# Experts stage of a two-layer network: which engine copies the down product out of PSUM

## The chip, the cores and the metric

The kernel runs on one core of a Trainium2 chip. The metric is the device time of one execution in microseconds, taken as the median of three runs; beside it stands one profiled execution, whose trace is read below. TensorE is called PE, VectorE DVE, ScalarE ACT, GpSimd POOL and SyncE SP, as in the profile.

## The reference

The input is 16 sequences of 256 tokens, 256 wide. Four blocks follow each other, each added to its input and layer-normed: a time-mixing block (a recurrence over the tokens), a mixture of experts, an attention block with 16 heads, and a gated network with a Hadamard transform. Only the mixture of experts matters here:

```python
probs = jax.nn.softmax(logits.astype(jnp.float32), axis=-1)
top_vals, top_idx = jax.lax.top_k(probs, K)                    # 4 of 16 experts
...
g = jnp.einsum('nh,ehi->eni', h, w_gate)                        # 256 -> 176
u = jnp.einsum('nh,ehi->eni', h, w_up)
y = jnp.einsum('eni,eih->enh', jax.nn.silu(g) * u, w_down)      # 176 -> 256
routed = jnp.einsum('enh,ne->nh', y, comb)
```

A shared network of the same kind, 704 wide, is added to `routed`.

## The kernel before

The kernel is a chain of stages in one program; each stage is a block with a hand-written instruction list for each engine, and the lists are tied by semaphores. The stage of the change is `expert_stage` (lines 1202 to 1457). An earlier stage has sorted the tokens by expert into slots in DRAM, 128 slots to a tile, so that a tile holds rows of few experts; there are 144 tiles (`SLOT_TILES`), worked off by `Fori` loops of 6 passes of 24 tiles (`BODY`).

For a tile n, the work is this. SP loads its 128 rows from `slots` into one of six buffers (`RING`). PE turns the rows (`turn_x`, L1285, four matmuls against an identity), ACT copies them out of PSUM as fp16 (`copy_x`, L1376), PE multiplies them with the expert's gate and up weights (`gate_up`, six matmuls in split fp16, recorded on lines 113 to 115 of the helper `split_matmul`), ACT takes the silu of the gate half (`silu`, L1382), DVE multiplies it with the up half and the slot's weight (`hidden`, L1424), PE turns the product (`turn_hidden`, L1303), ACT rounds it to fp16 out of PSUM (`split_hi`, L1387), DVE takes the rest (`split_lo`, L1430), PE multiplies with the down weights (`multiply_down`, six matmuls, lines 113 to 115), the 128x256 result is copied from PSUM bank 6 or 7 to `y` in SBUF (`keep`, L1437, on DVE), and POOL adds the rows to one of three accumulators in DRAM with an indirect DMA (L1357). `y` has six buffers (`YRING`), so `keep` of tile n waits, besides for the down product, for the landing of the addition of tile n-6 (semaphores `added`). POOL itself waits ahead of an addition for `y_done` and for the landing of the addition three tiles before, which used the same accumulator.

The lists are software-pipelined by hand. In one pass of the loop body for tile n, the engines do, in this order:

- PE: `turn_x(n+3)`, `gate_up(n+2)`, a register load of a later tile's expert, `turn_hidden(n+1)`, `multiply_down(n)`
- ACT: `silu(n+2)`, `copy_x(n+3)`, `split_hi(n+1)`
- DVE: `weigh(n+3)` (three small instructions, L1412 to L1417), `hidden(n+2)`, `split_lo(n+1)`, `keep(n)`
- POOL: the addition of n; at two of 24 tiles also a part of the next layer's weights is split (L1482, L1484)

DVE's and POOL's lists write out the first 24 tiles in straight line (`body(0, first=True)`) and loop over the other five passes; PE's, ACT's and SP's loop over all six. The straight-line pass is needed by the engine that has `keep`, since the first six tiles have no addition to wait for.

When the last addition has landed, the block ends and the attention stage loads the accumulators from DRAM.

Of the kernel before, what the change touches and what calls it, by code (L numbers as in the profile page):

```python
# [14 lines left out]
ACT = mybir.ActivationFunctionType  # L15
# [7 lines left out]
SEQS, T, H = 16, 256, 256  # L23
# [35 lines left out]
ACCS = 3  # L59
# [1142 lines left out]
def expert_stage(nc, k):  # L1202
# [9 lines left out]
    ITERS = SLOT_TILES // BODY  # L1212
    RING, YRING = LOADS_AHEAD, 2 * ACCS
# [3 lines left out]
    with ExitStack() as ctx:  # L1217
        def sb(name, shape, dt=F32):
            return ctx.enter_context(nc.sbuf_tensor("ex_" + name, shape, dt))

        def sem(name):
            return ctx.enter_context(nc.semaphore("ex_" + name))

        ps = k.ps
# [8 lines left out]
        y = sb("y", [P, YRING, H])  # L1233
# [3 lines left out]
        added = [sem(f"added{c}") for c in range(ACCS)]  # L1237
        prepared, add_waits = sem("prepared"), k.pool_waits
        x_turned, x_copied, up_done, sil_done, hid_done, turned, h_hi, h_lo, down_done, y_done, masked, weighed = (
            Count(sem(n)) for n in ("x_turned", "x_copied", "up_done", "sil_done", "hid_done", "turned",  # L1240
                                    "h_hi", "h_lo", "down_done", "y_done", "masked", "weighed"))
# [3 lines left out]
        def wait(eng, count, n):  # L1245
            eng.wait_ge(count.sem, count.after(n))

        def arrival(i, s):
            return i * (16 * BODY // RING) + 16 * (s // RING + 1)

        def additions(i, s):

            return i * (16 * BODY // ACCS) + 16 * (s // ACCS + 1)

        @block.sync
        def _(sp):
            def load(n, r):
                sp.dma_start(rows[:, r, :], k.d_slots[bass.ds(n * P, P)]).then_inc(loaded[r], 16)

            for r in range(RING):  # L1260
                load(r, r)
            with sp.Fori(0, ITERS) as i:
                for s in range(BODY):
                    n, r = i * BODY + s, s % RING
                    if s % (BODY // PREPS) == 0:
                        prep.load(sp, i * PREPS + s // (BODY // PREPS))
                    wait(sp, x_turned, n)
                    wait(sp, weighed, n)
                    load(n + RING, r)
            for r in range(RING):  # L1270
                sp.wait_ge(loaded[r], 16 * (SLOT_TILES // RING + 1))
# [99 lines left out]
        @block.scalar  # L1371
        def _(act):
            def copy_x(n, par):
                wait(act, x_turned, n)
                wait(act, up_done, n - 2)
                nc.scalar.activation(xt[:, par, :, :, :].rearrange("p a m t -> p (a m t)"), ps[:, par, :],  # L1376
                                     ACT.Copy).then_inc(x_copied.sem, 1)

            def silu(n, par):
                wait(act, up_done, n)  # L1380
                wait(act, hid_done, n - 2)
                nc.scalar.activation(sil[:, par, :], ps[:, 2 + par, 0:I_MOE], ACT.Silu).then_inc(sil_done.sem, 1)  # L1382

            def split_hi(n, par):
                wait(act, turned, n)
                wait(act, down_done, n - 2)
                nc.scalar.activation(hhi[:, par, :], ps[:, 4 + par, 0:EXPERT_BLOCKS * P], ACT.Copy)\  # L1387
                    .then_inc(h_hi.sem, 1)

            for c in (x_copied, sil_done, h_hi):  # L1390
                c.start(act)
            copy_x(0, 0)
            copy_x(1, 1)
            silu(0, 0)
            copy_x(2, 0)
            silu(1, 1)
            split_hi(0, 0)
            with act.Fori(0, ITERS) as i:
                for s in range(BODY):
                    n = i * BODY + s  # L1400
                    silu(n + 2, s % 2)
                    copy_x(n + 3, (s + 3) % 2)
                    split_hi(n + 1, (s + 1) % 2)

        @block.vector
        def _(dve):
            def weigh(n, r, turn, par, s):

                dve.wait_ge(loaded[r], turn)
                here = rows[:, r, H:].bitcast(F32)  # L1410
                wait(dve, weighed, n - 2)
                nc.vector.scalar_tensor_tensor(out=picked[:, par, :], in0=here[:, 1:1 + E],  # L1412
                                               scalar=k.own[:, bass.ds(n, 1)], in1=here[:, 1 + E:],
                                               op0=ALU.is_equal, op1=ALU.mult).then_inc(masked.sem, 1)
                nc.vector.tensor_scalar_max(token[:, s:s + 1], here[:, 0:1], k.own[:, 0:1])
                wait(dve, masked, n)
                nc.vector.tensor_reduce(weight[:, s:s + 1], picked[:, par, :], AX_X, ALU.add)\  # L1417
                    .then_inc(weighed.sem, 1)

            def hidden(n, par, s):  # L1420
                wait(dve, sil_done, n)
                wait(dve, turned, n - 2)
                wait(dve, weighed, n)
                nc.vector.scalar_tensor_tensor(out=hid[:, par, 0:I_MOE], in0=sil[:, par, :],  # L1424
                                               scalar=weight[:, s:s + 1], in1=ps[:, 2 + par, I_MOE:2 * I_MOE],
                                               op0=ALU.mult, op1=ALU.mult).then_inc(hid_done.sem, 1)

            def split_lo(n, par):
                wait(dve, h_hi, n)
                nc.vector.tensor_tensor(hlo[:, par, :], ps[:, 4 + par, 0:EXPERT_BLOCKS * P], hhi[:, par, :],  # L1430
                                        ALU.subtract).then_inc(h_lo.sem, 1)

            def keep(n, i, s, first):
                wait(dve, down_done, n)
                if not (first and s < YRING):
                    dve.wait_ge(added[s % ACCS], additions(i, s) - 16 * (YRING // ACCS))
                nc.vector.tensor_copy(y[:, s % YRING, :], ps[:, 6 + s % 2, 0:H]).then_inc(y_done.sem, 1)  # L1437

            for c in (hid_done, h_lo, y_done, masked, weighed):
                c.start(dve)  # L1440
            for n in range(3):
                weigh(n, n, 16, n % 2, n)
            hidden(0, 0, 0)
            hidden(1, 1, 1)
            split_lo(0, 0)

            def body(i, first=False):
                for s in range(BODY):
                    n = i * BODY + s
                    weigh(n + 3, (s + 3) % RING, arrival(i, s + 3), (s + 3) % 2, (s + 3) % BODY)  # L1450
                    hidden(n + 2, s % 2, (s + 2) % BODY)
                    split_lo(n + 1, (s + 1) % 2)
                    keep(n, i, s, first)

            body(0, first=True)
            with dve.Fori(1, ITERS) as i:
                body(i)


# [826 lines left out]
def build(nc, x, l0, vecs, route, moe, l1, w2, ident, had, att, bias, slots, accs, out):  # L2286
# [5 lines left out]
    with ExitStack() as ctx:  # L2292
        def sb(name, shape, dt=F32):
# [29 lines left out]
        feed_forward_stage(nc, k, "sh_", SH, I_MOE, SHARED_BLOCKS, [w[:, :, E:, :] for w in gate_up],  # L2323
                           [w[:, E * EXPERT_BLOCKS:, :] for w in down], 4, shared=True)
        expert_stage(nc, k)
        attention_stage(nc, k)
        at = C_Q + C_K + C_V + C_O
# [88 lines left out]
```

## Time and profile before

| what | us |
|---|---|
| median of three runs | 1718.93 (1718.85 to 1719.27) |
| the profiled execution's own time | 1720.74 |
| its span, from the first instruction to the last | 1718.9 |
| experts stage, from the first `keep` to the last | 599.3 to 902.2 |

The profiled execution is the one that the rows below come from. Its own time has 1.8 us around the span, and stands 1.8 us above the median of the runs.

### The profile page before, as it was taken

How to read it: one execution, taken by the hardware profiler on the slowest of the kernel's cores; microseconds unless marked ns; L12 is line 12 of the kernel's file. 1: busy time of each engine (PE TensorE's matmuls, PEld its weight loads, DVE VectorE, ACT ScalarE, POOL GpSimd, SP SyncE). 2: the span in 40 equal slices, each digit the busy share in tenths (PEclk: the TensorE clock that was granted, in tenths of full speed). 3: DMA queues.
4: the chain of work that ended last, by engine and by line, in shares of the span. 5: the costliest groups of instructions: out<-in, count | busy, mean ns of one | idle time of the engine just before them, and what ended most of it. 6: DMA issues, size and time to landing. Idle time of an engine off the chain costs nothing. (4 is left out here: it accounts for less than half of the span.)

```text
span 1718.9 us, 36258 instructions
## 1 busy us (share of the span) xinstructions
PE 1403.0 (82%) x10449; PEld 915.6 (53%) x10451; DVE 1111.2 (65%) x2630; ACT 790.5 (46%) x1578; POOL 886.4 (52%) x742
## 2 busy tenths in 40 slices
PE   4866753459999899999991588888798996999997
PEld 2433422337777677777770355555555563666664
DVE  6988881675655577777773676677666664455554
ACT  5766652325444355555551344443545442343443
POOL 2776762435555377888782166566575762000000
PEclk9987885579999999999995799999999997999999
DMA  8446462012323388888875300200000000000000
GB/s 259 145 141 216 140 199 72 0 38 105 108 104 114 114 140 145 142 142 142 142 133 175 104 2 2 75 1 1 2 1 2 1 1 1 11 16 12 15 22 25
DMA packets 100259, 137.74 MB, mean 80 GB/s; under 512 B 10705, under 2 KB 82769, under 8 KB 99793
## 3 DMA queue, kind: packets, MB, share of 16 engines
q1 hardware_dynamic: 73296, 98.81, 18.6%
q0 software_dynamic: 26880, 37.83, 12.5%
q8 instruction: 52, 0.85, 0.2%
q14 instruction: 31, 0.25, 0.1%
HBM read 59.42 MB, written 77.18 MB: 79 GB/s over the span
## 5 line engine op out<-in xcount | busy, mean ns | idle before, releaser
L1681 POOL TENSOR_TENSOR moe_lo<-moe_lo,moe_hi 128x512 f32<-128x512 f32 x192 | 252.7, 1332 | 184.0 <-ACT moe_lo L1876 182.1
L1357 POOL DMA_INDIRECT acc<-ex_y,ex_token x144 | 223.9, 1555 | 68.6 <-issue 46.8
L1876 ACT ACTIVATE moe_lo<-ps 128x512 f32<-128x512 f32 x192 | 114.3, 597 | 177.7 <-PE ps L1792 175.8
L1927 DVE TENSOR_REDUCE at_top<-ps 128x2 f32<-128x512 f32 (+1 forms) x204 | 130.5, 681 | 69.1 <-PE ps L1746 67.0
L1027 POOL DMA_INDIRECT slots<-sh_rows,sh_slot x128 | 124.3, 971 | 95.7 <-DVE sh_slot L1153 58.5
L1787 PE MATMUL ps<-at_q,moe_hi 128*128 128x512 f16 x384 | 118.9, 392 | 27.1 <-ACT moe_lo L1876 17.7
L113 PE MATMUL ps<-tm_xhi,l_hi 128*128 128x512 f16 x192 | 80.1, 417 | 60.6 <-POOL tm_xlo L261 55.7
L2121 POOL COPY ff_xc<-x 128x1024 f32 x9 | 10.3, 1141 | 219.6 <-PE ps L2134 210.3
L1382 ACT ACTIVATE ex_sil<-ps 128x176 f32<-128x176 f32 x146 | 46.3, 317 | 151.0 <-PE ps L115 150.0
L113 PE MATMUL ps<-ff_xhi,l_hi 128*128 128x512 f16 x256 | 98.0, 383 | 2.4 <-DVE ff_xlo L2215 2.4
L114 PE MATMUL ps<-ff_xhi,l_lo 128*128 128x512 f16 x256 | 98.0, 383 | 0.0
L115 PE MATMUL ps<-ff_xlo,l_hi 128*128 128x512 f16 x256 | 97.8, 382 | 0.0
L2250 DVE TENSOR_TENSOR moe_lo<-moe_hi,ps 128x512 f32<-128x512 f32 x64 | 43.7, 683 | 80.2 <-ACT moe_hi L2194 80.2
L1430 DVE TENSOR_TENSOR ex_hlo<-ps,ex_hhi 128x256 f16<-128x256 f32 x145 | 61.6, 425 | 51.4 <-ACT ex_hhi L1387 51.1
L113 PE MATMUL ps<-moe_hi,ex_xt 128*128 x292 | 92.6, 317 | 0.2
L115 PE MATMUL ps<-moe_lo,ex_xt 128*128 x292 | 91.8, 314 | 0.0
L114 PE MATMUL ps<-moe_hi,ex_xt 128*128 x292 | 91.8, 314 | 0.0
L1170 DVE SCALAR_TENSOR_TENSOR sh_hid<-sh_sil,gate,ps 128x176 f32<-128x176 f32 x128 | 50.6, 395 | 61.8 <-ACT sh_sil L1119 59.4
L1376 ACT ACTIVATE ex_xt<-ps 128x512 f16<-128x512 f32 x147 | 87.1, 592 | 7.1 <-PE ps L1285 6.9
L267 POOL CAST moe_hi<-tm_wraw 128x372 f32 (+1 forms) x64 | 55.3, 864 | 67.7 <-DMA tm_wraw<-in_moe 67.7
L1792 PEld LDWEIGHTS ps<-at_shift,moe_hi 128*128 128x128 bf16 x768 | 61.2, 101 | 48.3 <-issue 5.1
L1743 PE MATMUL ps<-at_cst 128*128 128x256 bf16 (+1 forms) x204 | 66.0, 323 | 24.0 <-DVE at_top L1927 13.3
(305 smaller groups left out, 4476.6 us busy)
## 6 DMA issues: line engine op xcount, KB each, us to landing
ex_rows<-slots SPq DMA_DIRECT2D x150, 144.5 KB
slots<-x SPq DMA_DIRECT2D x72, 289.0 KB, 4.4
tm_wraw<-in_moe SPq DMA_DIRECT2D x64, 186.0 KB, 2.4
acc<-x SPq DMA_DIRECT2D x16, 512.0 KB, 5.5
moe_lo<-acc SPq DMA_DIRECT2D x8, 1024.0 KB, 6.9
acc<-x SPq DMA_DIRECT2D x35, 128.0 KB, 7.4
moe_hi<-acc SPq DMA_DIRECT2D x4, 1024.0 KB, 10.6
out<-x SPq DMA_DIRECT2D x8, 512.0 KB, 2.9
```

The source lines that it names most:

```text
L113: nc.tensor.matmul(out, stationary[0], moving[0], start=first, stop=False, skip_group_check=True)
L114: nc.tensor.matmul(out, stationary[1], moving[0], start=False, stop=False, skip_group_check=True)
L115: return nc.tensor.matmul(out, stationary[0], moving[1], start=False, stop=last, skip_group_check=True)
L1027: nc.gpsimd.indirect_dma_start(k.d_slots, bass.IndirectOffsetOnAxis(slot[:, u, j:j + 1], 0), rows[:, u, :], None).then_inc(scattered[q], 16)
L1357: nc.gpsimd.indirect_dma_start(k.d_acc[s % ACCS], bass.IndirectOffsetOnAxis(token[:, s:s + 1], 0), y[:, s % YRING, :], None, compute_op=AL ...
L1376: nc.scalar.activation(xt[:, par, :, :, :].rearrange("p a m t -> p (a m t)"), ps[:, par, :], ACT.Copy).then_inc(x_copied.sem, 1)
L1430: nc.vector.tensor_tensor(hlo[:, par, :], ps[:, 4 + par, 0:EXPERT_BLOCKS * P], hhi[:, par, :], ALU.subtract).then_inc(h_lo.sem, 1)
L1681: nc.gpsimd.tensor_tensor(pr[:, v % RING_P, :], ex[:, v % RING_E, :], bias[:, g, t - kt, :, :].rearrange("p r n -> p (r n)"), ALU.mult)\
L1743: nc.tensor.matmul(out[:, :, nk - P:nk], eye, mask.unsqueeze(1).broadcast_to([P, heads, P]), start=True, stop=False, skip_group_check=True)
L1787: nc.tensor.matmul(out.rearrange("p (r n) -> p r n", r=REP), keys[e][:, g, kt * P:(kt + 1) * P], q[:, :, t * P:(t + 1) * P], start=e == 0, ...
L1876: nc.scalar.activation(ex[:, v % RING_E, :], ps[:, 3 + v % 2, :], ACT.Exp, scale=SCALE)\
L1927: nc.vector.tensor_reduce(top[:, t, g, r0:r0 + heads], ps[:, 1 + u % 2, :].rearrange("p (r n) -> p r n", r=heads), AX_X, ALU.max).then_inc ...
```

## The change

`keep` moves from DVE's list to ACT's, behind `split_hi(n+1)`, as an ACTIVATE with the function Copy. Its two waits and its signal `y_done` stay the same. With it moves the straight-line first pass: ACT writes out 24 tiles and loops five times, DVE now loops six times.

```diff
+            def keep(n, i, s, first):
+                wait(act, down_done, n)
+                if not (first and s < YRING):
+                    act.wait_ge(added[s % ACCS], additions(i, s) - 16 * (YRING // ACCS))
+                nc.scalar.activation(y[:, s % YRING, :], ps[:, 6 + s % 2, 0:H], ACT.Copy).then_inc(y_done.sem, 1)
+
-            for c in (x_copied, sil_done, h_hi):
+            for c in (x_copied, sil_done, h_hi, y_done):
                 c.start(act)
...
-            with act.Fori(0, ITERS) as i:
+            def body(i, first=False):
                 for s in range(BODY):
                     n = i * BODY + s
                     silu(n + 2, s % 2)
                     copy_x(n + 3, (s + 3) % 2)
                     split_hi(n + 1, (s + 1) % 2)
+                    keep(n, i, s, first)
+
+            body(0, first=True)
+            with act.Fori(1, ITERS) as i:
+                body(i)
...
-            def keep(n, i, s, first):
-                wait(dve, down_done, n)
-                if not (first and s < YRING):
-                    dve.wait_ge(added[s % ACCS], additions(i, s) - 16 * (YRING // ACCS))
-                nc.vector.tensor_copy(y[:, s % YRING, :], ps[:, 6 + s % 2, 0:H]).then_inc(y_done.sem, 1)
-
-            for c in (hid_done, h_lo, y_done, masked, weighed):
+            for c in (hid_done, h_lo, masked, weighed):
                 c.start(dve)
...
-            def body(i, first=False):
+            def body(i):
                 for s in range(BODY):
                     n = i * BODY + s
                     weigh(n + 3, (s + 3) % RING, arrival(i, s + 3), (s + 3) % 2, (s + 3) % BODY)
                     hidden(n + 2, s % 2, (s + 2) % BODY)
                     split_lo(n + 1, (s + 1) % 2)
-                    keep(n, i, s, first)
-
-            body(0, first=True)
-            with dve.Fori(1, ITERS) as i:
+
+            with dve.Fori(0, ITERS) as i:
                 body(i)
```

## Rows read from the trace of the kernel before

**Rows 1.** Busy time by stretch, experts stage: us, each engine, clock, DMA, GB/s.

```profile
851.00:902.00 51.00, 50.33 (x432) 36.26 (x432) 37.29 (x145) 26.00 (x73) 42.08 (x29) 1.00 0.82 135
sum 303.00, PE 299.78 PEld 215.37 DVE 220.80 ACT 154.92 POOL 242.62; mean PE 49.96 PEld 35.90 DVE 36.80 ACT 25.82 POOL 40.44
```

**Rows 2.** Timeline of one tile: start, duration, engine, line, operation [idle before].

```profile
803.74 0.31 PE L115 MATMUL ps<-moe_lo,ex_xt 128*128 x1
...
804.09 0.32 ACT L1382 ACTIVATE ex_sil<-ps 128x176 f32<-128x176 f32 x1 [1.09 <-PE ps L115]
...
804.30 0.59 ACT L1376 ACTIVATE ex_xt<-ps 128x512 f16<-128x512 f32 x1
...
804.67 0.27 PE L115 MATMUL ps<-moe_lo,ex_hhi 128*128 x1
...
804.78 0.39 ACT L1387 ACTIVATE ex_hhi<-ps 128x256 f16<-128x256 f32 x1
...
805.03 0.32 PE L113 MATMUL ps<-moe_hi,ex_xt 128*128 x1
...
805.54 0.41 DVE L1437 COPY ex_y<-ps 128x256 f32<-128x256 f32 x1
...
806.14 0.32 ACT L1382 ACTIVATE ex_sil<-ps 128x176 f32<-128x176 f32 x1 [0.97 <-PE ps L115]
```

**Rows 3.** Groups by line, ACT, experts stage: count, busy us, mean ns, idle before.

```profile
L1387 ACT ACTIVATE ex_hhi<-ps 128x256 f16<-128x256 f32 x143 | 56.0, 392 | 0.0
L1382 ACT ACTIVATE ex_sil<-ps 128x176 f32<-128x176 f32 x143 | 45.4, 317 | 147.9 <-PE ps L115 146.9 <-issue 1.0
```

**Rows 4.** Groups by line, DVE, experts stage.

```profile
L1424 DVE SCALAR_TENSOR_TENSOR ex_hid<-ex_sil,ex_weight,ps 128x176 f32<-128x176 f32 x143 | 56.9, 398 | 31.0 <-ACT ex_sil L1382 30.1 <-PE ps L1303 0.5
```

**Rows 5.** Groups by line, POOL, experts stage.

```profile
L1357 POOL DMA_INDIRECT acc<-ex_y,ex_token x142 | 220.8, 1555 | 68.0 <-issue 46.8 <-DVE ex_y L1437 19.3 <-DMA acc<-ex_y,ex_token 1.9
L1482 POOL CAST l_hi<-l_raw 128x544 f32 (+1 forms) x12 | 14.7, 1223 | 0.0
L1484 POOL TENSOR_TENSOR l_lo<-l_raw,l_hi 128x544 f32 (+1 forms) x12 | 14.5, 1211 | 1.9 <-POOL l_hi L1482 1.7
```

**Rows 6.** Timeline where the experts stage ends and attention begins.

```profile
904.72 1.55 POOL L1357 DMA_INDIRECT acc<-ex_y,ex_token  x1 [0.30 <-DMA acc<-ex_y,ex_token]
...
911.65 1.02 SPq L1635 DMA_DIRECT2D moe_lo<-acc  x2
```

**Rows 7.** One line each, the copy and POOL's additions: ns least/median/most, first to last.

```profile
L1437 DVE COPY ex_y<-ps x144: 411/414/425, 599.3 to 902.2; 128x256 f32<-128x256 f32 x144
L1357 POOL DMA_INDIRECT acc<-ex_y,ex_token x144: 1539/1554/1613, 600.5 to 904.7; - x144
```

**Rows 8.** One line of attention on ACT, a copy out of PSUM.

```profile
L1876 ACT ACTIVATE moe_lo<-ps x192: 578/597/632, 975.8 to 1422.3; 128x512 f32<-128x512 f32 x192
```

**Rows 9.** Timeline of POOL around one long wait.

```profile
834.13 1.55 POOL L1357 DMA_INDIRECT acc<-ex_y,ex_token  x1 [0.30 <-issue]
...
838.23 1.56 POOL L1357 DMA_INDIRECT acc<-ex_y,ex_token  x1 [0.69 <-issue]
841.63 1.55 POOL L1357 DMA_INDIRECT acc<-ex_y,ex_token  x1 [1.83 <-DVE ex_y L1437]
```

**Rows 10.** Timeline of DVE in the same stretch.

```profile
838.97 0.41 DVE L1437 COPY ex_y<-ps 128x256 f32<-128x256 f32 x1
```

**Rows 11.** Timeline of ACT in the first pass of the loop.

```profile
638.25 0.32 ACT L1382 ACTIVATE ex_sil<-ps 128x176 f32<-128x176 f32 x1 [1.03 <-PE ps L115]
638.68 0.60 ACT L1376 ACTIVATE ex_xt<-ps 128x512 f16<-128x512 f32 x1
```

**Rows 12.** DMA queues from 591 to 640 us: packets, MB, share of 16 engines.

```profile
q8 instruction: 4, 0.07, 0.7%
```

**Rows 13.** DMA queues from 700 to 900 us, all that moved something.

```profile
q0 software_dynamic: 13582, 12.37, 53.6%
q1 hardware_dynamic: 14406, 15.72, 28.4%
```

## The prediction, made before the result was known

> **What bounds the kernel now.** I read first the busy time by stretch over the experts stage, since nothing outside it is edited: PE works 299.78 of 303 us at a granted clock of 1.00, that is at its 2.4 GHz level [rows 1]. DVE works 220.80 and ACT 154.92. So all that an engine other than PE can give back here, by no longer making PE wait, is 3.2 us, 0.19% of the kernel. From the first copy to the last are 302.9 us for 143 steps [rows 7], 2.118 us a tile.
>
> Second comes the timeline of one tile, to see which waits lie close to PE [rows 2]. The last gate-up matmul ends at 803.74 + 0.31 = 804.05, and the silu starts 0.04 us later, at 804.09. The copy of the turned rows follows on ACT and ends at 804.30 + 0.59 = 804.89; the next gate-up starts 0.14 us later, at 805.03. This ring of two engines (gate-up, silu, copy, gate-up) is nearly as long as PE's own work: a delay of the silu or of that copy reaches PE almost at once. DVE is not in the ring. Its product waits for ACT's silu in most tiles, 30.1 us in all [rows 4]. The silu in turn is what ACT waits for, 147.9 us over 143 tiles or 1.03 us a tile, nearly all of it for PE's gate-up [rows 3].
>
> Third, POOL, because it takes what the copy makes. Its additions are 220.8 us busy, its two weight instructions 14.7 and 14.5 [rows 5], and between additions lie at least 0.30 us of its own issue [rows 9], 142 x 0.30 = 42.6. Together 292.6 of 303: POOL is loaded to 97%, lags behind PE after each weight part, and waits for the copy only now and then. It also closes the stage: its last addition starts at 904.72, 2.1 us after the last copy has ended (902.2 + 0.41), and the attention stage's loads follow at 911.65 [rows 6, 7].
>
> **The change, part by part.**
>
> Off DVE: a copy of 414 ns at each of 144 tiles [rows 7]. DVE's next work on PE's path, the hidden product, starts when ACT's silu is there [rows 4], so an earlier end on DVE is spent waiting for it. The slot weights are computed some 0.3 us earlier, and with them SP's load of rows six tiles ahead, for which PE does not wait. Value: 0.
>
> Onto ACT: the copy lands in the gap ahead of the next silu. ACT's instructions overlap by 0.11 us (804.09 + 0.32 = 804.41, the next starts at 804.30), so behind the rounding ACT is free at 804.78 + 0.39 - 0.11 = 805.06. The down product's last matmul ends at 804.67 + 0.27 = 804.94, and with the handover of 0.04 it is there at 804.98 [rows 2]. The wait for it is thus over before ACT could start. The duration is bounded by two rows: 392 ns for the same shape out of PSUM with an fp16 result [rows 3], and 597 ns for twice the columns with an fp32 result [rows 8]. It is not under 392 less the little that the type could save, nor over 597; I take 0.39, the row of the same shape. Then the copy ends at 805.45, and the next silu is due at 806.14: 0.69 us are left, and 0.48 at the upper bound. Value: 0, because the gap of PE's gate-up hides it; without that gap it would cost 0.28 us a tile (0.39 less the overlap), 40 us.
>
> Behind the copy on ACT stand now the next silu and the next turned rows, the very ring that PE waits for; on DVE it was the weights and the hidden product. So the second wait, for the landing of the addition six tiles before, must not come to bite. The worst place of the trace is the addition at 841.63. The profile names the DVE copy, but that had ended at 838.97 + 0.41 = 839.38 [rows 9, 10]; what was late is the landing of the addition third before, started at 834.13, some 7.2 us after its start. The copy that reuses its buffer comes three tiles behind the one at 838.97, near 845.3, and 0.5 earlier with the change: 3.2 us after that landing. Value: 0.
>
> The result is in SBUF 0.50 us earlier (805.45 against 805.54 + 0.41 = 805.95) [rows 2]. For PE, which needs the bank two tiles later, this is nothing. For POOL it counts where POOL had caught up, 19.3 us of waits [rows 5], most of it ahead of its first addition. From its last such place on (838.23, the one ahead of the long wait) it runs back to back to the end, so an earlier start there moves the last addition, and with it the attention stage. Bounds: 0 if the late landings set POOL's pace, -0.5 if the copy did. I take -0.5, as its additions are a chain from a place where it had no backlog.
>
> The straight-line pass: ACT now goes through new code twice, 24 tiles written out and then the loop's body, each longer by a third. In the first pass before, one hiccup shows: the turned rows start 0.43 us after the silu, not 0.21, as in other tiles [rows 2, 11], while instruction packets come in [rows 12]. That is 0.22 us once. Bounds: 0, and 0.22 x 2 x 4/3 = 0.6. I take +0.2 more. DVE loses its own straight-line pass; nothing shows there. Value: 0.
>
> Sum, against the profiled execution's own time: 1720.74 - 0.5 + 0.2 = 1720.4, or -0.02%. That execution stands 1.8 us above the median of the runs; applied to the median it gives 1718.93 - 0.3 = 1718.6. Any difference under 0.2% (3.4 us) I count as none, as that is about what a measurement of this kernel can tell from no change.
>
> **The rivals.**
>
> *ACT's list gets too long between silu and copy* (slower). If the additional waits move ACT's dispatch of the copy of turned rows by 0.05 us, each tile's gate-up is late by up to that: 143 x 0.05 = 7.2 us at most. The 0.14 us from copy to gate-up [rows 2] speaks for it; that ACT starts each instruction 0.11 us ahead of the former's end, so that it is fed in time, against it. PE's own stalls take part of it, so half: +3.6, 1722.5. It decides from 0.05 us a tile on.
>
> *The copy holds ACT past the gate-up's end* (slower), because it takes longer than the 1.08 us from 805.06 to 806.14. Each 0.1 us beyond costs 143 x 0.1 = 14.3; at 1.28 us +28.6, 1747.5. The rows of 392 and 597 ns speak against it.
>
> *ACT's longer body has to be fetched anew at each jump back* (slower). A packet of instructions took 0.7% of 16 engines over 49 us divided by 4, 1.4 us [rows 12]. If ACT waited that long at each of five entries, less the 0.69 us of cover, it would be +3.5, 1722.4. Against it: from 700 to 900 us, some 94 tiles and so three or four jumps back of every loop, only data queues moved anything [rows 13], and DVE's body has twice ACT's working instructions, 145 to 73 in 24 tiles [rows 1]. The Trainium skill has this as a rule (Runtime: NRT & Kernel Launch, section Instruction fetch mechanics): a taken branch whose target isn't in the two pages held makes the engine fetch it before it can go on. By that rule the trace agrees for the bodies as they are, and a body of four working instructions a tile would be held as DVE's six are.
>
> *POOL gets faster* (faster, within 0.2%). If DVE's copies were what makes an addition take 1555 ns in place of its least, 1539 [rows 5, 7], POOL would save 144 x 0.016 = 2.3 us, all at the stage's end: 1718.6 - 2.3 = 1716.3. The spread is small with copies falling anywhere in an addition, so little speaks for it. The Trainium skill describes such a lock (SBUF — State Buffer, section SBUF: two separate sides): a DVE instruction in a two-port mode keeps GpSimd from writing descriptors. By it too a copy out of PSUM at 414 ns for 256 columns, no faster than ACT's, would not be such a one.
>
> *PE loses all its idle* (faster): -3.2 with POOL's end following, and POOL's 2.3 with it: 1718.6 - 5.5 = 1713.1. PE's idle would have to come from DVE, and no wait of PE in the trace leads there.
>
> **How the numbers follow.** The forecast 0.84; dispatch slip 0.05; copy too long 0.02; fetches 0.03; POOL faster 0.04; PE's idle gone 0.02. The slip and the fetches end at the border of 0.2%, so half of each counts as slower: slower 0.025 + 0.015 + 0.02 = 0.06. Faster 0.02. Within 0.2% the rest, 0.92. The time is the likeliest case's, 1718.6. The range goes down to POOL's case, 1716.5, and up to half a slip and the runs' own scatter of 0.4, 1721.0; it leaves out some 0.12.
>
> **What would show it.** In the changed trace: PE's busy time in the stage still about 300 of 303 us; the copy on ACT at 0.39 to 0.41 us, directly behind the rounding, with ACT's idle ahead of the silu down from 1.03 to about 0.75 us a tile and still ended by PE; turned rows still 0.21 us behind the silu; DVE's idle ahead of the hidden product up by the copy's time; POOL's last addition about 0.3 to 0.5 us earlier than before, counted from the first copy of the stage. I would be wrong if the silu were released by ACT's own queue, if the copy waited for additions, if the tile's 2.118 us moved by over 0.02, or if instruction packets showed up after 700 us.

## The result, and the profile after

The changed kernel takes 1715.7 us (median of 12 runs, 1714.5 to 1717.5) against 1718.9 us for the kernel before (12 runs, 1716.8 to 1724.4). The ratio is 0.9979 [0.9971, 0.9987], by which it is 3.6 us faster. Two further measurements of the same kernels, on two chips, gave 0.9975 [0.9965, 0.9985] and 0.9974 [0.9963, 0.9986], 4.3 and 4.5 us. The forecast was 1718.6 us, with 1716.5 as the lower end of its range and 0.02 for any gain over 0.2%. It was wrong: the time lies below the range. The profiled execution of the changed kernel took 1715.66 us, its span 1713.8.

Busy time by stretch over the experts stage after the change (start and end, length, then PE, PEld, DVE, ACT, POOL with their instruction counts, clock, DMA share, GB/s):

```profile
596.60:898.60 302.00, 299.52 (x2573) 215.44 (x2570) 172.66 (x716) 197.12 (x574) 243.19 (x166) 1.00 0.83 141
```

Against [rows 1], taken to the same length, DVE has given up some 47 us of busy time and ACT has taken 43. PE looks as full as before: 99.2% busy, against 98.9%. The groups by line of the same stretch, first ACT, DVE and POOL:

```profile
L1394 ACT ACTIVATE ex_y<-ps 128x256 f32<-128x256 f32 x143 | 56.4, 394 | 0.6 <-PE ps L115 0.2
L1387 ACT ACTIVATE ex_hhi<-ps 128x256 f16<-128x256 f32 x143 | 56.1, 392 | 0.0
L1382 ACT ACTIVATE ex_sil<-ps 128x176 f32<-128x176 f32 x143 | 45.3, 317 | 104.2 <-PE ps L115 101.4 <-issue 2.8
...
L1436 DVE SCALAR_TENSOR_TENSOR ex_hid<-ex_sil,ex_weight,ps 128x176 f32<-128x176 f32 x143 | 56.8, 398 | 75.5 <-ACT ex_sil L1382 69.1 <-PE ps L1303 5.4 <-DVE ex_weight L1429 1.0
...
L1357 POOL DMA_INDIRECT acc<-ex_y,ex_token x142 | 220.8, 1555 | 66.4 <-issue 47.3 <-ACT ex_y L1394 18.4 <-DMA acc<-ex_y,ex_token 0.7
```

The copy costs ACT 394 ns, and it waits for next to nothing: 0.6 us in all. ACT's wait ahead of the silu fell from 147.9 us [rows 3] to 104.2, DVE's ahead of the hidden product rose from 31.0 [rows 4] to 75.5, and an addition on POOL costs its 1555 ns as in [rows 5]. The timeline of one tile after the change:

```profile
800.29 0.31 PE L115 MATMUL ps<-moe_lo,ex_xt 128*128 x1
...
800.64 0.32 ACT L1382 ACTIVATE ex_sil<-ps 128x176 f32<-128x176 f32 x1 [0.67 <-PE ps L115]
...
800.86 0.59 ACT L1376 ACTIVATE ex_xt<-ps 128x512 f16<-128x512 f32 x1
...
801.29 0.27 PE L115 MATMUL ps<-moe_lo,ex_hhi 128*128 x1
...
801.33 0.39 ACT L1387 ACTIVATE ex_hhi<-ps 128x256 f16<-128x256 f32 x1
...
801.60 0.40 ACT L1394 ACTIVATE ex_y<-ps 128x256 f32<-128x256 f32 x1
801.62 0.31 PE L113 MATMUL ps<-moe_hi,ex_xt 128*128 x1
```

The down product ends at 801.56 and the copy starts 0.04 us later, 0.27 behind the rounding's start. From silu to turned rows are 0.22 us, against 0.21 in [rows 2]. So the edit does on ACT what was said of it. To see where the time went, I measure the stage from PE's first matmul that turns rows (L1285) to POOL's last addition (L1357). One line each, of the kernel before, then after (least, median and most ns; first and last start):

```profile
L1285 PE MATMUL ps<-ex_ident,ex_rows x588: 219/219/314, 591.2 to 899.6; 128*128 128x128 f16 x196
```

```profile
L1285 PE MATMUL ps<-ex_ident,ex_rows x588: 219/219/314, 588.9 to 896.0; 128*128 128x128 f16 x196
L1357 POOL DMA_INDIRECT acc<-ex_y,ex_token x144: 1539/1554/1613, 597.9 to 900.8; - x144
```

Before, PE turns rows for 899.6 - 591.2 = 308.4 us, and the last addition [rows 7] starts 904.7 - 899.6 = 5.1 behind: 313.5 in all. After, 307.1 and 4.8: 311.9. The stage gave 1.6 us in this pair, about half of the result. The later start of the stage before (591.2, in two further traces 590.1 and 588.2; after 588.9, 590.0, 589.6) is scatter ahead of it, 589.8 against 589.5 in the mean. The other part shows in attention, which is not edited. Busy time from its first matmul to the start of the next stage, before and after:

```profile
939.01:1442.47 503.46, 415.62 (x3512) 264.80 (x3512) 335.66 (x646) 218.78 (x419) 299.72 (x243) 0.93 0.06 20
```

```profile
935.01:1437.51 502.50, 414.83 (x3512) 264.38 (x3512) 337.35 (x646) 218.88 (x419) 299.96 (x243) 0.93 0.06 20
```

### The profile page after: what moved, and what is told of

It reads as the page before. It is cut to its first block and busy times, and to the rows that moved or that the text cites. A ratio compares the mean times of both kernels' runs of the same rounds, so it can differ in the third digit from the quotient of the medians.

```text
span 1713.8 us, 36288 instructions
## 1 busy us (share of the span) xinstructions
PE 1403.0 (82%) x10450; PEld 915.4 (53%) x10451; DVE 1067.8 (62%) x2486; ACT 832.4 (49%) x1722; POOL 887.3 (52%) x742
## 5 line engine op out<-in xcount | busy, mean ns | idle before, releaser
L1357 POOL DMA_INDIRECT acc<-ex_y,ex_token x144 | 223.9, 1555 | 67.0 <-issue 47.6
L1436 DVE SCALAR_TENSOR_TENSOR ex_hid<-ex_sil,ex_weight,ps 128x176 f32<-128x176 f32 x146 | 58.0, 398 | 79.4 <-ACT ex_sil L1382 73.0
```

The source lines that it names most:

```text
L1357: nc.gpsimd.indirect_dma_start(k.d_acc[s % ACCS], bass.IndirectOffsetOnAxis(token[:, s:s + 1], 0), y[:, s % YRING, :], None, compute_op=AL ...
```

## The experiments

Three questions were open. Does the stage's gain come from the additions' earlier place (POOL's phase), or from DVE's relief? Why does attention change? And what does PE's busy time hide?

**The same two kernels again.** Four profiles, no edit.

> The changed kernel once more, for a second trace. First theory (phase): the gain comes from POOL's additions running 0.5 us earlier against PE, so that fewer of PE's register loads fall on an addition's first 0.3 us (there a load took up to 0.62 us, elsewhere 0.30), worth some 1.2 us of PE, and from the stage's last addition being 0.5 us earlier. It expects the experts stage, from PE's first turning matmul to the start of the last addition, at 311.5 to 312.3 us again (311.8 in the first trace of the change, 313.5 in that before), the 147 register loads at 46 to 47 us in all (47.6 before), and 0.15 to 0.25% off the kernel's time. Second theory (relieved DVE): the same numbers, as nothing is changed. Third (scatter between executions, most of it ahead of the experts stage): stage as before, 313.5, and a ratio of 0.999 to 1.001.

> The kernel before against itself: how far two medians of one kernel lie apart, and a second trace. Every theory: ratio 0.9995 to 1.0005. Phase: stage 313 to 314 us and register loads at 47.3 to 48 us in all, with long ones within 0.3 us behind an addition's start; scatter: the start of the experts stage moves by 2 to 3 us between the traces, as it did between the first two (591.2 and 588.9).

> The changed kernel again, so that it stands beside its copy with a wait on one chip. Stage, from PE's first turning matmul to the start of the last addition, 311.4 to 311.9 us; to PE's last matmul 308.6 to 309.2. Theory A (attention's time depends on when it starts): attention 502 to 503 us, ratio 0.997 to 0.998. Theory B (attention's times are scatter): ratio 0.9985 to 0.9992, the stage's 1.8 us alone.

> The kernel before, third trace. Later passes 250.8 to 251.4 us, last addition 313.2 to 313.8 behind the first turning. Attention by A 503 to 507 us again, as in the first two; by B as likely near 502.3, where the three traces of the change had it.

Again after: 0.9975 [0.9965, 0.9985]; after a third time: 0.9974 [0.9963, 0.9986]; before against itself: 1.0001 [0.9988, 1.0014]; before a third time, a single run: 1717.4 us. Attention took 503.5, 507.2 and 504.0 us in three traces of before and 502.5, 502.3 and 502.3 in three of after. The second of each:

```profile
938.08:1445.25 507.17, 419.40 (x3512) 266.01 (x3512) 335.75 (x646) 218.80 (x419) 299.69 (x244) 0.92 0.06 20
```

```profile
935.85:1438.18 502.33, 414.77 (x3512) 264.50 (x3512) 336.43 (x646) 219.05 (x419) 300.07 (x244) 0.93 0.06 20
```

The same 3512 matmuls take PE 419.4 us at a granted clock of 0.92 and 414.8 at 0.93; the other engines do not move. Time at the lower level of 1.2 GHz, added up, was 70.0, 80.6 and 73.9 us before, 65.4 to 65.6 after. So the result is two gains: the stage, 313.5, 313.7 and 313.2 before against 311.9, 311.8 and 311.4 after, 1.8 us in the mean; and attention, 504.9 against 502.4, 2.5 us in the mean of three each. The stretch between the two (34.3 against 34.1 us) and all that follows attention (276.3 against 276.4) differ by 0.2 us at most.

**Early addition, DVE still loaded.** The kernel before with the copy ahead of DVE's lower half:

```
                     hidden(n + 2, s % 2, (s + 2) % BODY)
-                    split_lo(n + 1, (s + 1) % 2)
                     keep(n, i, s, first)
+                    split_lo(n + 1, (s + 1) % 2)
```

> The copy stays on DVE, but ahead of its rounding rest instead of behind it, so that the result is in SBUF some 0.5 us earlier, as in the change, with DVE as loaded as before and ACT's list untouched. Phase: gains as much as the change, stage 311.5 to 312.5 us, POOL's additions 3.5 to 3.6 us behind PE's turning where it has caught up (4.1 before), register loads 46 to 47 us in all, ratio 0.998 to 0.999. Relieved DVE, and also a gain from where the straight-line first pass lies: nothing gained, stage 313 to 314 us, ratio 1.000.

> The copy early on DVE once more, for a second trace of PE's five later passes (119 tiles): 250.8 us in the first trace, against 250.9 to 251.3 in three traces with the copy at its old place on DVE and 250.1 to 250.5 in six of the change. If POOL's phase alone shortens them: 250.1 to 250.6. If DVE's relief is needed too: 250.7 to 251.3. Theory A for attention: 502 to 503 us if it starts where it does in the changed kernel, up to 507 if not; B: any value from 502 to 507.

0.9989 [0.9978, 1.0001]; in the second measurement a single run took 1715.7 us, against 1719.0 for one run of before. The stage took 312.7 us both times, 0.8 less than before. The timeline of DVE shows the copy released by PE, ahead of the lower half; then the two lines that measure the stage:

```profile
804.59 0.42 DVE L1437 COPY ex_y<-ps 128x256 f32<-128x256 f32 x1 [0.21 <-PE ps L115]
804.93 0.41 DVE L1430 TENSOR_TENSOR ex_hlo<-ps,ex_hhi 128x256 f16<-128x256 f32 x1
```

```profile
L1285 PE MATMUL ps<-ex_ident,ex_rows x588: 216/219/314, 591.0 to 899.3; 128*128 128x128 f16 x196
L1357 POOL DMA_INDIRECT acc<-ex_y,ex_token x144: 1539/1554/1613, 600.1 to 903.7; - x144
```

PE turns rows for 308.3 us, as before; the last addition lies 4.4 behind, not 5.1. POOL's least lag behind the turning is 3.45 us, as in after (3.47; before 3.99). So by this measure the early addition (the phase) gives POOL's part and nothing of PE's; a finer measure of PE's part follows below. The theory that the phase alone explains the stage fell here. Attention, 502.2 and 501.7 us in the two traces, was on the short side.

**DVE relieved or not, addition late.** After, with a second copy on DVE behind the lower half. ACT's copy signals this one, and only this one lets the addition go; nobody reads its result. In a variant it has 32 columns only:

```
+            def signal(n, s):
+                wait(dve, y_copied, n)
+                nc.vector.tensor_copy(late[:, s % 2, :], ps[:, 6 + s % 2, 0:H]).then_inc(y_done.sem, 1)
...
                     split_lo(n + 1, (s + 1) % 2)
+                    signal(n, s)
```

> ACT copies the result as in the change and carries the straight-line pass; DVE then copies the same columns of PSUM once more to a scratch tile at its old place and only then signals that the result is there, so that POOL sees it when it did before. Added work: one DVE copy a tile, whose result nobody reads. Phase: the gain is gone, stage 313 to 314 us, additions 4.1 us behind the turning again, register loads near 47.6 us, ratio 0.9995 to 1.0005. A gain from ACT's list or from the straight-line pass: stage 311.5 to 312.3 us, ratio 0.998. Relieved DVE: no gain here either, so that it is told from the phase by the other kernel.

> ACT copies the result as in the change; DVE then copies 32 of its columns to a scratch tile and only then signals POOL. DVE is relieved of most of its copy, but POOL's additions stay late, 3.8 to 4.1 us behind the turning. In the runs so far PE's part of the stage was 309.9 to 310.3 us in every kernel with a full copy on DVE, early or late, and 308.6 to 309.2 in those without. Relieved DVE: 308.6 to 309.2 here too. POOL's phase and DVE's relief both needed: 309.7 to 310.3. The last addition starts 313 us behind the first turning if PE does not gain, 312 if it does.

> ACT's copy with POOL told late by a small DVE copy, second trace. If DVE's relief alone shortens PE's later passes: 250.1 to 250.6; if the phase is needed too: 250.8 to 251.4 as in the first trace (251.2). Attention as in the other kernels that start it late: 503 to 507 us by A.

With the full copy: 0.9998 [0.9986, 1.0010], stage 313.1 us. ACT's copy and its straight-line pass, with DVE loaded and the addition late as before, thus give or cost nothing that shows. With 32 columns: 0.9977 [0.9966, 0.9988], a single run of the second measurement 1714.1 us, stage 312.1 both times, and attention once 505.2 and once 500.9 us. Timeline and lines of the small variant:

```profile
801.20 0.38 ACT L1396 ACTIVATE ex_y<-ps 128x256 f32<-128x256 f32 x1
...
801.62 0.19 DVE L1449 COPY ex_late<-ps 128x32 f32<-128x32 f32 x1
```

```profile
L1287 PE MATMUL ps<-ex_ident,ex_rows x588: 216/219/314, 590.3 to 897.7; 128*128 128x128 f16 x196
...
L1359 POOL DMA_INDIRECT acc<-ex_y,ex_token x144: 1540/1555/1615, 599.0 to 902.4; - x144
```

PE turns rows for 307.4 us, near after, though POOL's lag is 3.75. Over all traces that one figure falls into two groups. With a full copy on DVE (before three times, with the wait below, the two orders above) it is 308.0 to 308.5 in seven traces; without it (after and its kin, late and small) 306.8 to 307.5 in nine. That looks like DVE's relief alone, but the figure holds the start of the stage, which PE works at the clock's lower level: for 4.0 to 5.6 us in these traces, and for only 4.0 and 4.1 in the two of the small variant. Counted from the first turning of a hidden tile to the last, at the higher level but for 0.3 us at most, before, early copy, small variant and after read:

```profile
L1303 PE MATMUL ps<-ident,ex_hid x290: 272/273/326, 596.2 to 900.7; 128*128 128x128 f32 x145
```

```profile
L1303 PE MATMUL ps<-ident,ex_hid x290: 272/273/408, 596.3 to 900.5; 128*128 128x128 f32 x145
```

```profile
L1305 PE MATMUL ps<-ident,ex_hid x290: 272/273/325, 595.0 to 898.8; 128*128 128x128 f32 x145
```

```profile
L1303 PE MATMUL ps<-ident,ex_hid x290: 272/273/325, 594.2 to 897.1; 128*128 128x128 f32 x145
```

With the full copy late on DVE it is 303.9 to 304.7 us in five traces; with the full copy early 304.2 and 304.0; with the small copy late 303.8 and 303.9; with none, and the addition early, 303.0 to 303.3 in seven. So the early addition alone brings PE some 0.3 us and the lighter DVE alone some 0.5, neither clear of the 0.8 us by which the first five differ, and the two together 1.2, which is clear. The small copy still takes 0.19 us of DVE where the full one takes 0.41, so it relieves DVE by half only. Shown is thus that PE gains with both at once; what DVE's full relief alone would give, no run here shows. No wait of PE in the traces leads to DVE; where the time comes from is taken up at the register loads below.

**The moment at which attention starts.** The theory: attention's time depends on the moment at which it begins against the changes of the granted clock, and the change shifted that moment to a better one; some microseconds of wait ahead of it should undo that. The rival: a wait adds its length and no more. Two dummy writes on POOL at the end of the stage, ahead of attention, in after and in before:

```
                 pool.sem_inc(add_waits, 1)
+            for c, size in enumerate((1024, 1024)):
+                nc.gpsimd.memset(idle[:, 0:size], 0.0).then_inc(idled, 1)
+                pool.wait_ge(idled, c + 1)
```

In before the sizes are 768 twice; in the longest variant 1024 three times and 512.

> The kernel before with two fills of a scratch tile on POOL behind the last addition, about 1.5 us, so that the attention stage starts that much later; nothing else is changed. What is asked: the experts stage gives 1.8 us, the kernel 3 to 4, and attention, which is not edited, took 503.5 and 507.2 us in two traces before and 502.5 and 502.3 in two after, with the clock at its lower level for a longer part before. Theory A (attention's time depends on the moment at which it starts against the clock's steps): the wait brings the start to where the changed kernel has it, attention takes 502 to 503.5 us and the whole is not slower, ratio 0.9985 to 1.0000. Theory B (attention's times are scatter that the change has nothing to do with): 1.5 us slower, ratio 1.0005 to 1.0012.

> The changed kernel with about 2.0 us of such fills, so that attention starts about where it did before. A: attention goes back to 503.5 to 507 us and the whole gain is gone, ratio to the kernel before 0.9995 to 1.0010. B: only the 2.0 us are lost, ratio 0.9985 to 0.9990.

> The changed kernel with about 3.5 us of fills. A: past the bad place again, attention 502 to 503 us, ratio 0.9993 to 1.0000, so no slower than with 2.0 us of fills, though it waits 1.5 us longer. B: 3.5 us lost, ratio 0.9994 to 1.0000, and 0.0009 slower than the one with 2.0 us.

> The changed kernel with the 2.0 us of fills again. A: 3 to 5 us slower than the one without, ratio to the kernel before 0.9995 to 1.0010, attention 503.5 to 507 us. B: 2.0 us slower than the one without, 0.9997 to 1.0004 if that has 0.9985 to 0.9992.

> The changed kernel with 3.5 us of fills, second trace. The first had attention at 505.6 us, though by theory A it was to be 502 to 503. If A holds with a start that differs from run to run by a microsecond or two: anything from 502 to 506. Stage 311.4 to 311.9 us.

POOL's timeline of after with the wait, then its attention and that of its second measurement, on another chip:

```profile
899.97 1.55 POOL L1358 DMA_INDIRECT acc<-ex_y,ex_token  x1 [0.30 <-DMA acc<-ex_y,ex_token]
903.83 1.96 POOL L1372 MEMSET ex_idle<- 128x1024 f32 x2 [2.31 <-DMA acc<-ex_y,ex_token]
```

```profile
936.18:1440.15 503.97, 416.27 (x3512) 264.98 (x3512) 335.74 (x646) 218.64 (x419) 300.10 (x243) 0.93 0.06 20
```

```profile
938.97:1445.87 506.90, 419.42 (x3512) 266.22 (x3512) 335.76 (x646) 218.54 (x419) 299.83 (x243) 0.92 0.06 20
```

From the last addition to attention's first matmul are 936.18 - 899.97 = 36.2 us, and 36.4 in the second measurement, against 34.0 to 34.3 without the wait. These 2.1 to 2.3 us cost the whole gain: 1.0006 [0.9995, 1.0017] and 0.9994 [0.9982, 1.0005]. On the chip that ran both, that is 0.9994 - 0.9974 = 0.0020, 3.4 us, though those two intervals overlap at their ends. Attention went back to 504.0 and 506.9, values of before. Another 1.8 us of wait (38.0 and 38.1 in all) cost nothing more: 1.0003 [0.9993, 1.0012], a single run of the second measurement 1718.9 us. And before with 1.3 us of wait did not get measurably slower: 1.0001 [0.9988, 1.0013], attention 503.9. A cost that goes with the length would have been 2.1, 3.9 and 1.3 us. The medians, some 3.4 to 5.5, 4 to 5 and 0.2, do not follow it, but no single one excludes it. The start-moment theory wanted attention of after with the longest wait at 502 to 503; it was 505.6, and in the second trace:

```profile
938.97:1440.57 501.60, 414.36 (x3512) 263.73 (x3512) 335.23 (x646) 218.97 (x419) 300.08 (x243) 0.94 0.06 20
```

This and the second trace with the shorter wait begin attention at the same 938.97 us of their spans, and differ by 5.3 us. So the moment counted from the kernel's start does not decide. Counted against the clock's own steps it comes closer. PE from attention's first matmul on, in the shorter wait's second trace, then in the longest wait's (start and end, length, PE's busy time, clock, DMA share, GB/s):

```profile
938.97:944.30 5.33, 3.92 (x27) 0.50 0.84 278
944.40:958.00 13.60, 8.93 (x67) 1.00 0.38 120
```

```profile
938.97:945.50 6.53, 5.12 (x33) 0.50 0.96 297
945.70:969.00 23.30, 13.99 (x118) 1.00 0.16 50
```

The clock rises to its higher level some 5.4 us behind attention's first matmul in the one that took 506.9 us, some 6.6 behind it in the one that took 501.6. Over the 18 traces, a rise 8.1 to 8.5 us behind it went with 503.5 to 504.0 us (four traces); 6.63 to 7.52 us with 501.6 to 502.5 (six, the three of after and the two of the early copy among them); 5.3 to 5.5 us with 504.9 to 507.2 (three); and in the five traces between 5.81 and 6.58 us attention took anything from 500.9 to 505.6. The three traces of before have 8.5, 5.5 and 8.1, none of them in the short group; the shorter wait put after's two at 8.2 and 5.4, back where before was. So the start-moment theory fits when the moment is counted against the clock. This was read from the traces afterwards, the border between the groups is unexplained, and no run was made to test it. Shown is that attention varies by 5 us with the granted clock; that the change moves it to the short side is borne out by three traces against three, by the wait that undoes it, and by the total.

**What PE's busy time hides.** PE's queue loads the number of the expert for a later tile into a register, between gate-up and the turning of the hidden tile, once a tile. One kernel loads four numbers at every fourth tile; the other does without the load in the loop, and so leaves out the choice of the expert:

```
-                    experts.append(load_expert(n + AHEAD))
+                    if s % 4 == 0:
+                        experts.extend(load_experts(n + AHEAD, 4))
```

```
-                    experts.append(load_expert(n + AHEAD))
+                    experts.append(experts[s])
```

> The changed kernel with four experts fetched at every fourth tile by one call, in place of one expert at each tile; the same values, so nothing of the computation changes. Phase theory (PE's register loads that meet an addition's start stall it): PE's time between gate-up and the hidden product's turn shrinks; if the four come with one load, the stage falls from 311.8 to 308 to 310 us, where POOL, loaded to 97%, takes over, ratio 0.9955 to 0.9970; if they come as four loads in a row, 0.3 us each, more of them stick out and it gets slower, 313 to 320 us, ratio 0.998 to 1.003. Rival (register loads don't matter): as the changed kernel, ratio 0.9975.

> The changed kernel without PE's register load in the loop: each tile takes the weights of one of the first three tiles' experts, so the choice of the expert is left out, and the matmuls are the same in number and shape. If the stall ahead of the hidden product's turn is the register load, PE's time there falls by 6 us or so and POOL, loaded to 97%, becomes the bound: last addition 306 to 309 us behind the first turning, additions lagging more and more behind PE. If the stall is something else, 311.4 to 311.9 us.

Four at once: 1.0104 [1.0086, 1.0122], 18 us slower. A load for four took 1.0 to 1.27 us. Timeline of PE at such a place, and then of the kernel before at one of its longest single loads (POOL's addition and PE), with the line of all its loads:

```profile
781.85 0.31 PE L115 MATMUL ps<-moe_lo,ex_xt 128*128 x1
782.77 0.41 PE L1309 MATMUL ps<-ident,ex_hid 128*128 128x128 f32 x2 [0.61 <-issue]
```

```profile
781.51 1.56 POOL L1357 DMA_INDIRECT acc<-ex_y,ex_token  x1 [0.30 <-issue]
...
781.98 0.31 PE L115 MATMUL ps<-moe_lo,ex_xt 128*128 x1
782.49 0.41 PE L1303 MATMUL ps<-ident,ex_hid 128*128 128x128 f32 x2 [0.20 <-issue]
```

```profile
L1276 PEldq TENSOR_LOAD <-expert x147: 296/302/622, 589.8 to 900.1; - x147
```

Without the load, a single run took 1714.2 us; busy time by stretch and the two lines:

```profile
600.00:892.00 292.00, 284.76 (x2536) 232.94 (x2534) 169.29 (x705) 192.62 (x564) 237.14 (x163) 0.99 0.83 144
```

```profile
L1285 PE MATMUL ps<-ex_ident,ex_rows x588: 219/219/314, 590.2 to 892.3; 128*128 128x128 f16 x196
L1357 POOL DMA_INDIRECT acc<-ex_y,ex_token x144: 1540/1555/1614, 599.2 to 900.5; - x144
```

PE turns rows for 302.2 us, 4.9 less than in after (to the hundredth, 302.16 against 307.06), although the clock stood at its lower level for 3.4 us within them. The time from the last gate-up matmul to the turning of the hidden tile, above its least and summed over all tiles, falls from 6.5 us in after to 0.3: this is PE's stall at the register load. PE's busy time for one matmul falls from 299.52 / 2573 = 0.1164 us to 284.76 / 2536 = 0.1123, so a part of what the view calls busy was no work of PE's. The last addition comes only 1.6 us earlier (310.3 after the first turning, against 311.9) and now lies 8.1 behind PE: POOL has become the bound.

The sum of all register loads was 47.2 to 48.1 us in the three traces of before and 46.5 to 46.8 in those of after; loads that began within 0.3 us behind the start of an addition took 0.479 us in the mean in before (14 loads), the others 0.307. The stall counted as above was 7.2 to 8.0 us with the full copy late on DVE (five traces), 7.3 and 7.2 with it early, 7.2 and 7.3 with the small copy, 6.5 to 6.8 without (seven): in the mean 7.63, 7.23, 7.25 and 6.67. The 0.40, 0.38 and 0.96 us less stand beside the 0.3, 0.5 and 1.2 that PE gained, so most of PE's part is a shorter stall at the register loads. Why the loads are shorter with a lighter DVE and an earlier addition is open.

The Trainium skill puts a register load at about 200 ns for each register, even in bulk (Runtime: NRT & Kernel Launch, section Instruction fetch mechanics). Here one takes 302 ns and up to 622, and four in one load 1.0 to 1.27 us; the measurement decides.

No version here that computes the same is clearly faster than the change.

## Why the prediction was wrong, point by point

- **The copy on ACT, 0.39 us, directly behind the rounding, hidden in the gate-up's gap: right.** It took 0.394 us, 0.27 behind the rounding's start; ACT's wait ahead of the silu shrank from 147.9 to 104.2 us, 1.03 to 0.73 a tile, as foretold (about 0.75).
- **The second wait does not bite: right.** The copy's idle time is 0.6 us in all.
- **POOL's last addition 0.5 us earlier behind its chain: right, within 0.2.** The last addition lay 5.1, 5.7 and 5.0 us behind PE's last turning in three traces of before and 4.8, 4.4 and 4.5 in three of after, 0.7 less in the mean; the early copy on DVE alone gave as much. The place was another than argued: POOL did not run back to back from 838.23, but waited 1.37 us more at 853.9 and once more for DVE's copy at 884.2, and only from there ran on to the end.
- **DVE's relief, "Value: 0", and the earlier result, "For PE ... this is nothing": wrong.** PE's part fell from 308.2 to 307.1 us in the mean of three, and by 1.2 us from the first to the last turning of a hidden tile, with both together. The argument was that an engine other than PE can give back only PE's idle 3.2 us, and that no wait of PE leads to DVE. But the 299.78 us of [rows 1] are not all matmul: PE stalled for some 7.6 us at its register loads with the full copy late on DVE, for 6.7 without that copy and with the addition early, and for 0.3 without the load. The rival that had PE gain had the right sign; its mechanism, all idle gone, is not what happened.
- **The straight-line pass, +0.2: did not show.** The first 24 tiles took 51.4 to 51.7 us in before's three traces, 51.2 to 51.3 in after's, and 51.2 in the kernel with ACT's straight-line pass and the full copy late on DVE. A part of the difference is PE's gain above; no new cost of fetching shows.
- **The sum, 1720.74 - 0.5 + 0.2: wrong where it stops.** It took all that follows the stage as fixed. Attention's 503.5 us came out at 502.3 to 502.5 after, against 503.5 to 507.2 before, in the mean 2.5 us. This is the largest missed term, larger than the stage's 1.8, and it went with where attention's start lay against the rise of the clock.
- **The rivals on the slow side: all fell.** Neither a slip of ACT's dispatch nor a long copy nor fetches at the jump back show: silu to turned rows stayed at 0.21 us in the median, and the kernel with ACT's new list and DVE's old load ran at 0.9998.
- **POOL faster: fell.** Its additions took 1539/1554/1613 ns before and after, though 144 copies had left DVE. The Trainium skill describes a lock between DVE and GpSimd (SBUF — State Buffer, section SBUF: two separate sides); the trace agrees that this copy was no such one.
- **The alarm was set too wide.** A tile's time moved from 2.118 to (898.1 - 596.6) / 143 = 2.108 us, by the starts of the first and last copy, as in [rows 7]. The text asked for 0.02, and 143 x 0.02 = 2.9 us is already most of the 3.4 us that a measurement can tell.

Mechanism aside, the stage alone, 1.8 us, would have stayed within the 0.2%. It is attention that carried the result past it, and of attention's part the place is shown, and a tie to the clock's rise that was found afterwards, not the cause.

## What to carry to other kernels

A PE that the profile shows 99% busy may still stand at its own sequencer for 1.6% of that time (4.9 of 307 us here); before writing "value 0", compare the busy time of one matmul with a stretch or a run that lacks the suspected instruction. A sum that ends with the edited stage needs one more line: how much the stages behind it vary between executions of the same kernel, here 503.5 to 507.2 us for attention, for that is the size of what a shift of their start against the clock's steps can bring or cost. And where a hundred tiles follow each other, set the alarm for one tile at the measurement's resolution divided by their number, here 0.02 us at most.

## What the runs showed of the hardware that was not expected

- The same matmuls of attention took 501.6 or 506.9 us in two executions that began them at the same 938.97 us, with granted clocks of 0.94 and 0.92; the clock rose some 6.6 us behind the first of them in the one, some 5.4 in the other.
- A register load on PE's queue took 0.30 us in the median, and up to 0.62 in before; the 14 that began there within 0.3 us behind the start of an indirect addition on GpSimd took 0.479 us in the mean.
- Taking a 414 ns copy per tile off DVE, with the addition 0.5 us earlier, shortened PE's part by 1.2 us over 144 tiles with no wait between the two in the trace; some 1.0 of it is a shorter stall of PE at its register loads. Why the loads got shorter is open.
